# Four-row transfers over all sixteen channels, and every fourth row in a partition

### Which function is being tuned?

```
y[o,i,j] = x[o,i,j]
         + sum_c xn[c,i,j] * W8[c,o] + sum_c xn[c,j,i] * W6[c,o]     # direct and transposed
         + rowterm[o,i] + colterm[o,j] + const[o]                    # from row sums, column sums, diagonal
         + (i == j) * diagterm[o,i]
```

### Which lines change?

Row index within a block was q * 64 + m for partition part q (0 to 3) and slot m; it becomes m * 4 + q. A direct transfer was 16 channels x 8 consecutive rows into 16 partitions (128 KB, four to a unit); it becomes 16 channels x 4 consecutive rows into 64 partitions (64 KB, eight to a unit), for loads and for stores. In "turned" the four elements that go to the four parts q of one transposed column were 64 elements apart; they become neighbours. The arithmetic, the buffers, the waits between engines and the strip transfers stay.

```diff
-PIECE_DMAS = Q * 16
+UNIT_LOADS = M_UNIT * 16
+UNIT_STORES = M_UNIT * 16
...
             v = turned[base:base + H, par, :].rearrange("p (b c r) -> p b c r", b=SB, c=C8)
-            return v.rearrange("p b c (q m) -> p m b c q", q=Q)[:, k * M_UNIT:(k + 1) * M_UNIT]
+            return v[:, :, :, k * M_UNIT * Q:(k + 1) * M_UNIT * Q].rearrange("p b c (m q) -> p m b c q", q=Q)
...
-        def unit_rows(t, at_block, k, rr):
+        def line_dram(t, at_block, k, m):
             r, s = at_block
-            return t[:, bass.ds(r * B + (rr * M_BLOCK + k * M_UNIT), M_UNIT), bass.ds(s * B, B)]
-
-        def unit_slot(t, base, k, rr):
-            lo = unit_cols(k)
-            return t[base + rr:base + H:Q, lo:lo + UNIT].rearrange("p (m s) -> p m s", s=B)
-
-        def load_rows(eng, at_block, k, rr):
-            eng.dma_start(unit_slot(mixed_flat, LOWER, k, rr), unit_rows(x, at_block, k, rr)).then_inc(direct_loaded[k % SLOTS_IN], 16)
+            return t[:, bass.ds(r * B + (k * M_UNIT + m) * Q, Q), bass.ds(s * B, B)]
+
+        def line_slot(t, base, k, m):
+            lo = unit_cols(k) + m * B
+            return t[base:base + H, lo:lo + B]
+
+        def load_unit(eng, at_block, k):
+            for m in range(M_UNIT):
+                eng.dma_start(line_slot(mixed_flat, LOWER, k, m), line_dram(x, at_block, k, m)).then_inc(direct_loaded[k % SLOTS_IN], 16)
...
             def store_unit(at_block, k):
-                for rr in range(Q):
-                    pool.dma_start(unit_rows(out, at_block, k, rr), unit_slot(result, UPPER, k, rr)).then_inc(direct_stored[k % SLOTS_IN], 16)
+                for m in range(M_UNIT):
+                    pool.dma_start(line_dram(out, at_block, k, m), line_slot(result, UPPER, k, m)).then_inc(direct_stored[k % SLOTS_IN], 16)
...
-            vec_m = vec.rearrange("p (r q m) -> p q r m", q=Q, m=M_BLOCK)
+            vec_m = vec.rearrange("p (m q) -> p q m", q=Q)
...
-                lo = unit_cols(k) + k * M_UNIT
-                step = B + 1
-                here = result[UPPER:P, lo:lo + M_UNIT * step].rearrange("p (m s) -> p m s", s=step)[:, :, 0:B].rearrange(
-                    "p m (q w) -> p m q w", q=Q)[:, :, :, 0]
+                lo = unit_cols(k) + k * M_UNIT * Q
+                step = B + Q
+                here = result[UPPER:P, lo:lo + M_UNIT * step].rearrange("p (m s) -> p m s", s=step)[:, :, 0:Q]
```

More of the change, by code:

```diff
@@ L53 @@
 STRIPS_LATE = range(12, 16)
-PIECE_DMAS = Q * 16
+UNIT_LOADS = M_UNIT * 16
+UNIT_STORES = M_UNIT * 16
 SLOTS_IN = 4
-ALL_DIRECT = BLOCKS * (UNITS // SLOTS_IN) * PIECE_DMAS
+ALL_DIRECT = BLOCKS * (UNITS // SLOTS_IN) * UNIT_STORES
 STRIP_DMAS = C * 16
@@ L217, in place @@
             return r, r if diag else eng.snap(eng.to_reg(s))
[L219 to L225, removed]
         def channel_dram(t, at_block, c):
@@ L307, in _ @@
             for k in range(SLOTS_IN):
-                for rr in range(Q):
-                    load_rows(sp, first, k, rr)
+                load_unit(sp, first, k)
             sp.wait_ge(tables_summed, 1)
@@ L321, in block_rows @@
                     sp.wait_ge(mixed, unit_mixed[k])
[L322 to L326, removed]
+                    if k + SLOTS_IN < UNITS:
+                        load_unit(sp, here, k + SLOTS_IN)
+                    else:
+                        load_unit(sp, following, k + SLOTS_IN - UNITS)
             with sp.Fori(0, PAIR_BLOCKS // 2 - 1) as i:
@@ L453, in evacuate_block @@
                         bias_slices(p + 1, 1 - par, next_diag)
-                    wait_if(act, direct_stored[k % SLOTS_IN], p * (2 * PIECE_DMAS) + (k // SLOTS_IN) * PIECE_DMAS)
+                    wait_if(act, direct_stored[k % SLOTS_IN], p * (2 * UNIT_STORES) + (k // SLOTS_IN) * UNIT_STORES)
                     if k % 2 == 0:
@@ L537, in mix_block @@
                 for k in range(UNITS):
-                    pe.wait_ge(direct_loaded[k % SLOTS_IN], p * (2 * PIECE_DMAS) + (k // SLOTS_IN + 1) * PIECE_DMAS)
+                    pe.wait_ge(direct_loaded[k % SLOTS_IN], p * (2 * UNIT_LOADS) + (k // SLOTS_IN + 1) * UNIT_LOADS)
                     pe.wait_ge(turned_ready, p * UNITS + (k + 1))
```

### What did one profiled run look like?

One profiled execution on the slowest core, in us unless ns is written; L12 is line 12 of the kernel. 1 busy time (PEld: TensorE's weight loads), 2 busy tenths in 40 slices (PEclk: granted clock), 3 DMA queues, 4 the chain that ended last, 5 costly groups with the idle time before them and its releaser, 6 DMA issues.

```text
span 2767.3 us, 30119 instructions
## 1 busy us (share of the span) xinstructions
PE 1927.1 (70%) x5594; PEld 662.1 (24%) x5594; DVE 2398.1 (87%) x2102; ACT 1294.6 (47%) x2840; POOL 872.1 (32%) x1604
## 2 busy tenths in 40 slices
PE   6666666666667666766667677676767576778877
PEld 0000000001222222222222222232222222233333
DVE  7777777776799999999999999999999899966766
ACT  4666665654343443433344343353434344345545
POOL 0000000000243544443444444344444335433334
PEclk7667666667798898888888887898888889989989
DMA  9999999998899999999999999999999999999996
GB/s 403 422 421 421 422 421 421 421 421 206 207 283 255 282 286 268 298 276 269 267 273 297 258 297 267 294 285 264 302 268 274 252 294 277 281 280 288 266 278 187
DMA packets 451883, 840.86 MB, mean 304 GB/s; under 512 B 58382, under 2 KB 353294, under 8 KB 418958
## 3 DMA queue, kind: packets, MB, share of 16 engines
q1 hardware_dynamic: 211600, 428.21, 46.4%
q0 software_dynamic: 91136, 268.54, 31.9%
q10 hardware_dynamic: 148990, 142.68, 19.7%
HBM read 570.75 MB, written 268.44 MB: 303 GB/s over the span
## 4 chain that ended last, share of the span: by engine, by line
DVE 29%; issue 24%; DMA 16%; ACT 12%; ACTq 11%; PE 6%; SPq 1%; POOL 0%; DVEq 0%; POOLq 0%
DVE turned L736 17%; DMA turned<-in_x 14%; DVE mixed_in L637 11%; ACTq L269 10%; ACT mixed_in L409 7%; PE psum L545 5%; ACT result L460 4%; DMA mixed_in<-in_x 1%; PE psum L551 1%; SPq L269 1%; DMA out<-result 1%; ACT mixed_in L404 1%; ACTq L394 0%; POOL out L348 0%; SPq L265 0%
## 5 line engine op out<-in xcount | busy, mean ns | idle before, releaser
L545 PE MATMUL psum<-mixed_in,mix 128*128 128x512 f32 x2304 | 1244.0, 690 | 583.8 <-DVE mixed_in L637 278.4
L460 ACT ACTIVATE result<-psum,per_row_now 128x256 f32<-128x256 f32 x2304 | 870.0, 490 | 1066.6 <-issue 428.0
L344 POOL DMA_DIRECT2D out<-result x1152 | 610.7, 531 | 1490.9 <-ACT result L460 1150.1
L637 DVE STREAM_TRANSPOSE mixed_in<-turned 64x2048 f32<-64x2048 f32 x288 | 1056.8, 3670 | 23.6 <-PE psum L551 13.1
L736 DVE STREAM_TRANSPOSE turned<-result 64x2048 f32<-64x2048 f32 x224 | 826.2, 3689 | 53.3 <-ACT result L460 46.8
L545 PEld LDWEIGHTS psum<-mixed_in,mix 128*128 128x128 f32 x2304 | 491.0, 221 | 1219.8 <-issue 837.4
L493 PE MATMUL psum<-turned,result 128*32 128x512 f32 x2048 | 422.9, 914 | 218.8 <-DMA turned<-in_x 218.8
L592 DVE BATCH_NORM_STATS2 result<-turned 128x6 f32<-128x512 f32 x640 | 394.7, 679 | 0.0
L348 POOL DMA_DIRECT2D out<-turned x448 | 261.3, 584 | 396.3 <-DVE turned L736 312.9
L551 PE MATMUL psum<-along_now,spread 96*128 96x512 bf16 x1152 | 297.0, 379 | 7.4 <-ACT along_now L437 7.4
L404 ACT ACTIVATE mixed_in<-turned 128x2048 bf16<-128x2048 f32 x96 | 183.3, 1910 | 229.9 <-DMA turned<-in_x 229.9
(11 more groups left out here) (94 smaller groups left out, 111.2 us busy)
## 6 DMA issues: line engine op xcount, KB each, us to landing
turned<-in_x SPq DMA_DIRECT2D x256, 1024.0 KB, 14.2
mixed_in<-in_x SPq DMA_DIRECT2D x1152, 128.0 KB, 8.8
out<-result POOLq DMA_DIRECT2D x1152, 128.0 KB, 7.4
turned<-in_x ACTq DMA_DIRECT2D x544, 256.0 KB, 11.7
out<-turned POOLq DMA_DIRECT2D x448, 256.0 KB, 8.2
turned<-in_x SPq DMA_DIRECT2D x32, 256.0 KB, 11.9
result<-in_weights ACTq DMA_DIRECT2D x31, 1.0 KB, 5.8
result<-in_consts SPq DMA_DIRECT2D x1, 290.5 KB, 5.3
```

The lines of the kernel that those rows point to most:

```text
L344: pool.dma_start(unit_rows(out, at_block, k, rr), unit_slot(result, UPPER, k, rr)).then_inc(direct_stored[k % SLOTS_IN], 16)
L460: one = nc.scalar.activation(result[:, lo:lo + B], banks[:, m, :], ACT.Identity, bias=per_row_now[:, par, k * M_UNIT + m:k * M_UNIT + m + 1])
L545: nc.tensor.matmul(banks[j], mix[:, :], mixed_flat[:, lo:lo + BANK], start=True, stop=False, skip_group_check=True)
L637: v.transpose(unit_side(mixed_flat, UPPER, k), unit_strips(UPPER, par, k)).then_inc(turned_ready, 1)
```

### How long did it take before?

| what | value |
|---|---|
| median of 3 runs (lowest, highest) | 2774.57 us (2766.06, 2778.68) |
| the profiled execution's own time; its span | 2768.99 us; 2767.3 us |
| busy: DVE, PE, ACT, POOL | 87%, 70%, 47%, 32% |
| moved by DMA; mean | 840.86 MB; 304 GB/s |
| mixed_in<-in_x: transfers, KB each, issue to landing | 1152, 128 KB, 8.8 us |
| out<-result: transfers, KB each, issue to landing | 1152, 128 KB, 7.4 us |

### What was predicted before the run?

The prediction took DMA transfers to bound pair and diagonal passes, with VectorE's transposes just behind. It summed 2775 us + 44 (completion packets) + 40 (smaller store packets) - 20 (hidden) to about 2840 us, range 2600 to 2920.

### What happened to the run time?

New time over old: 1.2751, so slower.

The changed kernel took 3553.22 us (median of 10 runs, 3505.35 to 3594.52) against 2774.51 us for the kernel before: a ratio of 1.2751, with a 95% interval of 1.2699 to 1.2802. The ratio is taken over the changed kernel's fast runs alone, for its runs spread by 2.5% (the two medians would give 1.2807). The profiled execution, 3593.41 us with a span of 3591.7 us, lies at the upper end of that spread.

A forecast was written before the change was run, and what follows sets the result against it.

The forecast's parts named there:

- The cause that it gave: Direct transfers: 1152 more loads and 1152 more stores, with their completion packets and possibly smaller store packets, cost DMA engine time.
- what is moved stays: Direct transfers behind the statistics: the same data is moved, while 1152 more loads and 1152 more stores are added.
- the sum: Whole kernel: 2775 us before, plus 44 for completion packets, plus 40 for store packets, minus 20 hidden: about 2840 us.
- 64 us in all: DMA engines and issue: the net addition from 44 us, 40 us and 20 us hidden.
- completion packets: Each direct transfer brings 16 small ones; 36,900 more at about 19 ns each cost 44 us over 16 engines.
- stores in smaller packets: Direct stores may fall from some 4 KB to 1 KB packets: up to 100 us more, counted as 40.
- a fixed cost: VectorE's transposes: strided reads and writes cost the same, 3670 and 3689 ns, which spoke against the 16-byte line rule.
- the prediction's rival: VectorE's transposes come down from 1.8 to 1.3 ns per element with four neighbours in "turned"; chance 4 in 10.
- The strongest way to the other side: Transposes shed a quarter of VectorE's 1880 us (4 in 10); if transfers give way (then 6 in 10), near 2600 us.
- the transfers limit both stages: Pair and diagonal passes: full DMA engines are the shared limit (0.99 share, 278 GB/s in diagonal passes), VectorE's transposes just behind.

### Why was the prediction wrong: the place of the rows in memory?

The prediction forecast slower, 2840 us, and the kernel came out at 3553 us, far outside its range. The cause that it gave was the wrong one, and that it had the direction right was largely luck: with the rows moved apart again, the rest of the change cost 1.4%, a dearer number of transfers set against faster transposes.

- **The step that failed is "what is moved stays".** The prediction counted bytes, transfers and packets, and took the engine time per KB of a packet of given size to stay. But the new numbering also brings a unit's 32 rows of each channel together: before, four groups of eight rows lay 64 rows (512 KB) apart, after, all 32 follow each other (their 1 KB pieces, 8 KB apart, lie within 256 KB). That is the main cause of the loss. The changed kernel with only the groups moved 32 rows apart took 2840.07 us, 1.0143 times the kernel before instead of 1.2751 times; the kernel before with only its groups moved together took 3439.54 us beside 2799.48. Engine time per stored KB was 51 ns before, 75 after, 49 with the rows moved apart, 74 with the old transfers moved together. (That the kernel with its rows apart took the very 2840 us that were forecast is chance: it has the faster transposes, and the issue of loads as its limit, neither of which the sum had.)
- **The added cost of the transfers' number was mis-sized.** The prediction had 64 us in all, for completion packets and for stores in smaller packets. Cutting the old transfers in two cost 135 us, and cutting those of 128 KB in two where the rows lay together 248. The store packets did not become smaller: the trace has 65,536 of 4 KB in both kernels. What the number costs with the rows apart shows in part as issue on SyncE's queue. It held 1% of the chain of waits before and 21% with the old transfers cut in two; in the changed kernel with its rows apart it put out one 64 KB load per 0.87 us without a pause and held 54%. What completion packets alone cost was not separated.
- **The transposes were judged wrongly.** The equal times of the strided reads and the strided writes were taken as a sign of a fixed cost. With four neighbours both fell by more than a third, from 3670 and 3689 ns to 2307 and 2303, or 1.1 ns per element where the prediction's rival had 1.3. The Trainium skill (SBUF — State Buffer, Door 1: The DMA port swizzle, the note on cachelines) says that repeated accesses to a 16-byte line run at full rate and that each step to a new line costs. This trace agrees in the direction: four neighbouring f32 are 16 bytes. The strongest way to the other side, faster transposes, was therefore real, but worth less than its 2600 us: the neighbours alone, with the old transfers (rows paired wrongly, the work the same), took 2677.31 us beside 2806.36. VectorE lost some 700 us of work and the kernel 129 us of time, for the DMA engines stood right behind it (0.99 busy at 297 GB/s in a stretch of pair passes).
- **That the transfers limit both stages held.** In the changed kernel the DMA engines stayed full at 203 GB/s, where they had moved 282, and TensorE's wait for direct rows went from 63.6 to 987.6 us.
- **The parts do not add up.** Rows together (+640), twice the number (+135) and faster transposes (-129) make 646 us; the change cost 779. That twice the number costs more where the rows lie together (248 against 135 us) would cover most of the rest. Nor need the transposes be worth the same there. The kernel with 128 KB transfers, rows together and faster transposes took 3223.08 us, 216 less than the old kernel with its groups moved together. But its transfers also take every fourth row, and no run separates the two. Most of these parts rest on one run each.

What in the memory makes neighbouring rows dear was not tried. The Trainium skill (DMA: Bandwidth & Descriptors, Latency and other measured facts) reports copies that lose up to half their rate when lock-stepped streams have a pitch of several MiB, and infers that they fall on the same memory channel. Here 16 channels of 16.8 MB are walked in step in all kernels, and no run varied that pitch; the loss appeared only when the rows in flight lay close. Nor was it separated whether loads or stores must lie apart.

### What carries over to other kernels?

When an arrangement changes which rows are in flight together, the price per byte can change with every transfer's size and number kept, so read engine time per KB of each queue before and after, not the busy share, which stood near 1.00 in both kernels here. Two effects of one renumbering can be had apart: first choose what makes the engine's accesses neighbours, then choose which of those groups share a unit. With the groups 32 rows apart the changed kernel came back to 1.0143 times the kernel before, with its faster transposes kept; fewer, larger transfers on top of that were not tried. An engine that gets faster beside full DMA engines can return little: 700 us less of VectorE's work gave 129 us with the old transfers.

### What was not expected of the hardware?

- Loads whose own addresses had not changed became dearer too: in the changed kernel the strip loads went from 61 to 74 ns per KB. The place of the direct rows alone does not do it, for in the old kernel with its groups moved together they took 62. Among the kernels with rows together they took 74 to 76 where the stores went in 64 KB from 64 partitions, and 62 to 68 where they went from 16; each figure is from one profile.
- The same 32 x 32 transposes of 64 x 2048 f32 take 3.67 us with elements 256 bytes apart, 3.63 us with elements 32 bytes apart (the kernel before with its groups moved together: 3630 and 3642 ns), and 2.31 us with four neighbours, whether the strided side is read or written.
- An issue costs nearly the same for 64 KB as for 128 KB: 514 against 531 ns in the mean on GpSimd, 554 against 562 ns in the median on SyncE.
